# Sixteen weight conversions in HBM move to other slots of the up pass

**Trace summary.** One profiled execution on the slowest core, in us unless ns is written; L12 is line 12 of the kernel. 1 busy time (PEld: TensorE's weight loads), 2 busy tenths in 40 slices (PEclk: granted clock), 3 DMA queues, 4 the chain that ended last, 5 costly groups with the idle time before them and its releaser, 6 DMA issues.

```text
span 1403.1 us, 24783 instructions; the slowest of 8 cores (1389.6 to 1403.1 us)
## 1 busy us (share of the span) xinstructions
PE 1281.0 (91%) x8080; PEld 697.8 (50%) x8080; DVE 1080.5 (77%) x1471; ACT 684.5 (49%) x892; POOL 459.2 (33%) x425
## 2 busy tenths in 40 slices
PE   0369899999989999999899999899999999999999
PEld 0234344455545554447566566665444444444444
DVE  6877787798876998956777878768777777778775
ACT  5787575888864454433554554543223322323231
POOL 6766664565643675730222222120000000000000
PEclk9989999999999999999999999999999999999999
DMA  7689987888855589944564564297232224222312
GB/s 220 167 154 220 249 170 181 249 242 274 253 163 188 174 278 324 316 143 140 144 192 107 184 192 99 83 297 227 73 93 69 58 59 93 74 68 59 91 45 61
DMA packets 156351, 227.01 MB, mean 162 GB/s; under 512 B 103424, under 2 KB 106752, under 8 KB 152000
## 3 DMA queue, kind: packets, MB, share of 16 engines
q1 hardware_dynamic: 155488, 216.77, 51.6%
q0 software_dynamic: 736, 8.65, 5.4%
HBM read 144.38 MB, written 73.92 MB: 156 GB/s over the span
## 4 chain that ended last, share of the span: by engine, by line
PE 67%; DVE 13%; issue 6%; DMA 6%; ACT 3%; SPq 2%; POOL 2%; DVEq 1%; ACTq 0%; POOLq 0%
PE psd L768 10%; PE psg L751 9%; PE psu L751 9%; PE psg L692 7%; PE psu L692 7%; PE psd L717 7%; PE psP L833 4%; PE psP L845 3%; PE psT L664 3%; PE psP L937 3%; DMA hin<-s_h 2%; DVE wbm L1382 1%; DMA wl<-wdown 1%; PE psP L955 1%; DVE wq L1399 1%
## 5 line engine op out<-in xcount | busy, mean ns | idle before, releaser
L1837 POOL TENSOR_TENSOR wl<-wl,wiv 128x1024 f32<-128x1024 f32 (+1 forms) x68 | 174.6, 2567 | 106.1 <-DVE wiv L1387 106.0
L692 PE MATMUL psg<-Wcg,xqT 128*128 128x512 bf16 (+1 forms) x768 | 176.7, 375 | 3.5 <-ACT Wcu L1093 3.5
L692 PE MATMUL psu<-Wcu,xqT 128*128 128x512 bf16 (+1 forms) x768 | 169.6, 364 | 0.0
L751 PE MATMUL psg<-Wg,xqT 128*128 128x512 bf16 x720 | 157.3, 362 | 0.0
L751 PE MATMUL psu<-Wu,xqT 128*128 128x512 bf16 x720 | 157.3, 362 | 0.0
L717 PE MATMUL psd<-Wd,hqT 128*128 128x512 bf16 x704 | 156.7, 379 | 0.0
L768 PE MATMUL psd<-Wd,hqT 128*128 128x512 bf16 x660 | 144.9, 379 | 0.5 <-DMA hqT<-hqB 0.5
L1206 ACT ACTIVATE sg<-psg 128x512 f32<-128x512 f32 x90 | 50.1, 557 | 175.0 <-PE psg L751 175.0
L1874 POOL TENSOR_SCALAR rs<-mv 128x1 f32<-128x1 f32 x31 | 6.8, 218 | 382.6 <-DVE mv L1528 364.4
L664 PE MATMUL psT<-ident,wq 128*128 128x128 bf16 x528 | 45.5, 236 | 82.0 <-DVE wq L1399 55.6
L692 PEld LDWEIGHTS psu<-Wcu,xqT 128*128 128x128 bf16 x768 | 75.7, 99 | 80.0 <-issue 5.0
(11 more groups left out here) (156 smaller groups left out, 2414.6 us busy)
## 6 DMA issues: line engine op xcount, KB each, us to landing
hin<-s_h SPq DMA_DIRECT2D x16, 1408.0 KB, 9.9
s_h<-hc SPq DMA_DIRECT2D x80, 256.0 KB, 6.6
xin<-x SPq DMA_DIRECT2D x32, 512.0 KB, 10.8
wl<-wgate SPq DMA_DIRECT2D x22, 512.0 KB, 6.3
wl<-wup SPq DMA_DIRECT2D x22, 512.0 KB, 5.9
xl<-s_x SPq DMA_DIRECT2D x17, 512.0 KB, 5.1
wl<-wdown SPq DMA_DIRECT2D x16, 512.0 KB, 5.3
s_x<-xin SPq DMA_DIRECT2D x16, 512.0 KB, 10.0
```

What stands on the lines that cost most here:

```text
L692: m = t.matmul(ps[n % 3][:, 0:mw], xqT0[i][:, kk * 128:(kk + 1) * 128], Wc[w][c % 3][:, kk * mw:(kk + 1) * mw], start=(kk == 0), stop=(kk ...
L751: m = t.matmul(ps[n % 3][:, 0:mw], xT[:, kk * 128:(kk + 1) * 128], z["W" + w][:, DK * m0 + kk * mw:DK * m0 + (kk + 1) * mw], start=(kk == ...
L1837: done(g.tensor_tensor(wb(x), wb(x), over16(iv, nb), ALU.mult), name + "_scaled", *key)
```

**Old kernel.**

| what | value |
|---|---|
| median time | 1401.68 us (3 runs, from 1401.34) |
| time of the profiled execution | 1404.68 us |
| its span on the slowest core, core 0 | 1403.1 us |
| spans of the eight cores | 1389.6 to 1403.1 us |
| TensorE busy | 1281.0 us (91%) |
| VectorE busy | 1080.5 us (77%) |
| ScalarE busy | 684.5 us (49%) |
| GpSimd busy | 459.2 us (33%) |
| DMA queue q1 (all DMAs but the conversions, mostly) | 216.77 MB, 51.6% of 16 engines |
| DMA queue q0 (started by GpSimd: the conversions and two small loads) | 8.65 MB, 5.4% of 16 engines |

**Computes.**

```python
x = x + 0.5 * ffn(layernorm(x), w_gate, w_up, w_down)
x = x + attention(layernorm(x), Wq, Wk, Wv, Wo, Wg1, Wg2, gamma, beta)
x = x + 0.5 * ffn(layernorm(x), w_gate, w_up, w_down)

def ffn(x, w_gate, w_up, w_down):          # fp4 linear = both sides rounded to the grid
    h = silu(fp4_linear(x, w_gate)) * fp4_linear(x, w_up)
    return fp4_linear(h, w_down)

def attention(x, ...):
    q, k, v = lrpe(x @ Wq), lrpe(x @ Wk), x @ Wv      # 16 heads of 64
    out = einsum('bhnm,bmhd->bnhd', einsum('bnhd,bmhd->bhnm', q, k) * tril, v)
    return norm(out * sigmoid(x @ Wg1 @ Wg2)) @ Wo
```

**Change tried.** The first four conversions (q) keep their slots but the list behind them is another: k goes to slots 34, 38, 42, 46, and v and o go to every second slot from 85 to 99.

```diff
@@ -62,7 +62,7 @@
 HROUND = {85: (0, "A"), 87: (0, "B"), 93: (1, "A"), 95: (1, "B"), 97: (2, "A"), 99: (2, "B")}
 HGRID = {87: (0, "A"), 88: (0, "B"), 95: (1, "A"), 97: (1, "B")}
 CASTS = {s: ("qkvo"[i // 4], i % 4)
-         for i, s in enumerate((2, 4, 5, 6, 7, 11, 14, 17, 20, 23, 26, 29, 32, 35, 40, 45))}
+         for i, s in enumerate((2, 4, 5, 6, 34, 38, 42, 46, 85, 87, 89, 91, 93, 95, 97, 99))}
 IMAGES = {}
```

**Forecast.** The prediction took full DMA engines to bound 105 to 210 us: 5 to 6 us of idle time and about 1 us of slow clock go, 1 to 2 us return late, about 5 us less: 1397 us, between 1389 and 1404 us.

**Outcome.** The edit cost 2.6% of the run time.

The kernel became slower. Its ratio to the kernel before is 1.026, with a 95% interval of 1.015 to 1.037, so whether it lost more than 2% is not settled. Before ran in 1400.4 to 1407.7 us (four runs, median 1401.5). The changed kernel took 1431.95, 1433.09 and 1452.41 us; in the longest of these two cores had a granted clock of 0.96 and were the slowest. The profiled execution took 1433.09 us, and its cores span 1417.2 to 1431.5 us (before: 1389.6 to 1403.1).

What follows compares the result with a forecast made beforehand.

Steps and rivals of the forecast that it cites:

- I price its delay at 1 to 2 us: End of the up pass: three conversions going out near 417 us delay TensorE by 1 to 2 us.
- The down pass behind it loads three tiles ahead and hides the rest: Start of the down pass: loading three tiles ahead hides what remains of the late conversions' delay, so no further loss.
- the 13 us of DMA time of the first burst: Near 417 us: three conversions add 13 us of DMA time where hin of tiles 1 and 2 loads and hc is stored.
- the shares of two stretches (0.14, then 0.75): End of the up pass: DMA share is 0.75 where the conversions go out, after a stretch of 0.14.
- The early gain: From 105 to 210 us: without eight conversions, 5 to 6 us of TensorE idle and about 1 us of slow clock go.
- the shares of 0.99 to 1.09 in three short stretches: From 105 to 210 us: the 16 DMA engines are full, with shares of 1.05, 1.09 and 0.99.
- Nothing gives that back: From 210 to 345 us: TensorE is busy 134.83 of 135 us, so the early gain is kept before 345 us.
- The way to the other side: End of the up pass: late hin stalls VectorE and the clock falls; 10 us lost against 5 gained gives 1407 us.
- The chance of 0.01 for a loss of over 2%: Whole kernel: slower by over 2% had chance 0.01, within 2% 0.98, faster by over 2% 0.01.

**Why the prediction was wrong.**

**Main cause.** Eight conversions of v and o were put into the last slots of the up pass, and there they cost 29.4 us (42.2 us before, 71.6 after, from the last weight piece to the first matmul of the down pass). With these eight alone spread over the middle of the pass, the stage took 42.2 us again; the kernel still took 1.7% more than before, because the eight then cost 22 us in the middle. In the late stage the packets of one conversion took 3.7 to 4.3 us of all 16 DMA engines by core, 29 to 34 us for eight. They went out in bursts on GpSimd's queue. While they stood there, the loads of hin (the down pass's input tiles) and the stores of hc (the up pass's results), on the other queue, hardly moved: on the slowest core 0.57 MB in 15 us, where 3.74 MB went before. There the load of hin took 22.98 us and one store of hc 27.93 us. VectorE takes its work in order and waited for both, and TensorE stood still for 9.3 and 20.5 us. Its granted clock was 0.50 after the second wait (the lower level, 1.2 GHz), where the first unit took 5.7 us instead of 3.5.

**Step that failed: "I price its delay at 1 to 2 us", and "The down pass behind it loads three tiles ahead and hides the rest".** The first prices a burst of three conversions, the second puts the other five at nothing. This was the mis-sized term. With three conversions left in the late slots the stage took 7.7 us more, not 1 to 2 (one run). The five of the second burst were not hidden at all: the other 21.7 of the 29.4 us came with them. They go out before the up pass's last stores of hc, and the buffers of hc and the first tiles' hin are needed before the down pass can begin. I had the 13 us of DMA time of the first burst, but compared the shares of two stretches (0.14, then 0.75) instead of adding up the stage. Before, the other work takes about half of the engines (0.48 to 0.54 by core from 405 to 485 us), some 21 us of the 42 us stage, and 29 to 34 us more makes 50 to 55 us. That alone is an excess of 8 to 13 us, by this estimate. The sum doesn't give the rest. By it three conversions (some 33 us in 42) or eight of half the bytes (some 36 us) would fit, yet they cost 7.7 and 8.5 us. What it leaves out is that a load or a store that VectorE waits for stands behind the burst, even where the stage as a whole has DMA time to spare. With three late conversions VectorE still waited 10.5 us for one load of hin on core 7.

**The early gain was right in kind, a little small.** I had said that 5 to 6 us of idle time and 1 us of slow clock go when eight conversions leave 105 to 210 us. The last token tile came 4.1 us earlier in the median of the cores (6.3 us on core 0, from which I had reckoned). But the shares of 0.99 to 1.09 in three short stretches had misled me about what bounds that stage. Over all of it the share was 0.89 to 0.93 by core. With the conversions gone it fell to 0.51 to 0.55, and TensorE still idled 6 to 8 us of 105. On core 0 it waited 7.4 us of these for weight pieces that VectorE rounds, and 8.9 us before, so most of these waits did not hang on the conversions. The DMA engines had room for them there: eight conversions cost 4 us, half a microsecond each.

**"Nothing gives that back" was not quite right.** The stretch from the last token tile to the last weight piece took 200.2 us instead of 198.4, so 1.8 us came back as a loss. It shows from 210 to 345 us, where I had counted on TensorE staying busy as before: it was busy 131.1 to 134.1 us of 135 by core, against 134.2 to 135.0 before. The four conversions of k ran there at the times at which those of o had run before (209.7 to 260.7 us on core 0, before 207.3 to 260.6), so their number is not the cause; the cause stays open.

**The way to the other side was named rightly, with a size far off.** I had written that a burst may delay hin until VectorE stalls before its work on hc and the clock falls, for 10 us lost against 5 gained. It did, and a store of hc did the same at the second burst, 29.4 us in all. The chance of 0.01 for a loss of over 2% was far too small.

**What the packets' length does.** A conversion moved in 16 packets of 32 KB. Cut into packets of 2 KB, with the same bytes in the same slots, the other queue got 56.4% of the engines where the conversions had 46.4% (core 5, 415 to 430 us), instead of 15.1% and 91.3%, and the stage took 64.5 us instead of 71.6. So a quarter of the loss went with the long packets. The Trainium skill, page "DMA: Bandwidth & Descriptors", section "Queues, rings and completion order", states that each DMA engine takes turns between its queues packet by packet, and these shares fit that: with long packets on one side turns are far from equal shares, with short ones they came near. Halving the late bytes, with the same number of DMAs and packets of half the length, took 20.9 of the 29.4 us away, more than short packets alone. As short packets gave 7 of these at most, the bytes are the larger part, if the two effects simply add up.

**What stays open.** Runs of the changed kernel scatter more (1432 to 1452 us) than those of before (1400 to 1408). How much of the loss the order of issue has by itself, apart from the bytes, was not measured, nor what halved bytes in packets of full length would cost. The runs with three late conversions and with half the bytes are single runs; there the marks of eight cores (47.1 to 53.6 and 48.2 to 53.7 us for the stage) carry the argument, and not the kernel's time.

**What to carry to other kernels.**

Before moving background DMAs, add up DMA engine time for each stage with and without them, and divide by the stage's length. Here the sum for the late stage was larger than the stage, and time was lost. But a sum that fits is no promise: three conversions, or eight of half the size, fitted into that stage and cost 7.7 and 8.5 us. What counts is not how busy the DMA engines are but who waits for what the moved DMAs delay. A stage with a share of 0.9 that drops to 0.54 without the conversions was the right home for them, and one at 0.5 whose loads and stores are a round trip between two passes was not. Eight conversions cost 4 us early, 22 us one at a time in the middle, 35 us in bursts in the middle and 29 us in bursts at the end, and six cost 15 us at the start of the down pass. DMAs given slot numbers on an engine that idles there do not keep their spacing: on the slowest core those of slots 85, 87 and 89 left within 1.5 us, as soon as that engine got to them.

**What the runs showed of the hardware.**

- The packets of a conversion from float32 to bfloat16 between two places in HBM (1 MB read, 0.5 MB written) took 3.7 to 4.3 us of all 16 DMA engines at the end of the changed kernel's up pass, in 16 packets, and 4.4 us in 256 packets (core 0). Three issued together on an idle GpSimd took up to 20.1 us to land on the slowest core.
- While such conversions stood in their queue, a load of 1.4 MB on the other queue took 22.98 us; on the same core and in the same stage the kernel before took at most 9.7 us for one.
- Splitting each conversion's rows into packets of 2 KB changed the share of the conversions' queue from 91.3% to 46.4% and that of the other from 15.1% to 56.4% (core 5, 415 to 430 us), and the engine time of the conversions little (48.5% of 60 us for 3.67 MB, then 58.7% for 4.18 MB, on core 0).
